# Filler matmuls ahead of the transposes of normalised tiles: none for three batches, one instead of two for two others

**Profile.** The page is one execution under the profiler, slowest core; times in us unless marked ns, Lnnn a source line. Parts: engine busy times, 40 slices in busy tenths (PEclk is TensorE's granted clock), DMA queues, the critical chain, the costliest instruction groups (busy, mean ns, idle before and its releaser), DMA issues.

```text
span 1148.7 us, 18796 instructions
## 1 busy us (share of the span) xinstructions
PE 1075.9 (94%) x6508; PEld 678.1 (59%) x6508; DVE 772.6 (67%) x1325; ACT 677.3 (59%) x1452; POOL 480.9 (42%) x431
## 2 busy tenths in 40 slices
PE   2699999999999999999999999999999998999896
PEld 1466666666666666777666666644344333554785
DVE  4587777777777777446665753378899983765433
ACT  2477777777777777334444442327777776666230
POOL 4376677666666666224432323130120121336333
PEclk9899999999999999999999999999999999999999
DMA  4321111111211111100100000341303022220000
GB/s 131 60 52 38 38 37 38 37 38 40 49 43 38 38 37 37 47 1 1 47 1 2 1 1 1 91 126 38 92 11 83 1 51 44 57 47 1 1 10 28
DMA packets 34283, 44.04 MB, mean 38 GB/s; under 512 B 10287, under 2 KB 16751, under 8 KB 34192
## 3 DMA queue, kind: packets, MB, share of 16 engines
q1 hardware_dynamic: 33184, 39.33, 14.7%
q0 software_dynamic: 1008, 3.53, 1.0%
HBM read 18.40 MB, written 7.66 MB: 23 GB/s over the span
## 4 chain that ended last, share of the span: by engine, by line
PE 79%; DVE 7%; issue 4%; ACT 4%; SPq 2%; POOL 2%; DMA 1%; POOLq 0%; DVEq 0%; ACTq 0%
PE out_bank L916 10%; PE pt_bank L905 10%; PE score_pair L898 10%; PE score_pair L1154 6%; PE out_bank L1098 6%; PE pt_bank L1077 3%; PE score_pair L1286 3%; PE proj_bank L885 2%; PE score_pair L945 2%; PE proj_bank L935 2%; PE score_pair L1054 2%; PE out_bank L962 2%; PE proj_bank L874 2%; PE proj_bank L879 2%; PE pt_bank L952 2%
## 5 line engine op out<-in xcount | busy, mean ns | idle before, releaser
L737 POOL TENSOR_TENSOR arena<-arena,rden 128x1024 f32<-128x1024 f32 x128 | 240.7, 1894 | 167.7 <-DVE rden L1501 167.7
L1566 DVE TENSOR_REDUCE nmax<-score_pair 128x2 f32<-128x1024 f32 (+1 forms) x160 | 179.6, 1134 | 34.5 <-PE score_pair L1058 19.4
L1316 ACT ACTIVATE arena<-score_pair,nmax 128x512 f32<-128x512 f32 x256 | 175.4, 698 | 1.6 <-DVE nmax L1497 0.8
L898 PE MATMUL score_pair<-k_turn,split 128*128 128x512 f32 x512 | 161.3, 427 | 15.0 <-DMA k_turn<-split 12.9
L1497 DVE TENSOR_REDUCE nmax<-score_pair 128x2 f32<-128x1024 f32 x128 | 153.1, 1217 | 14.9 <-PE score_pair L898 13.8
L905 PEld LDWEIGHTS pt_bank<-ident,arena 128*128 128x128 f32 x1024 | 117.6, 141 | 64.7 <-issue 47.3
L1389 ACT ACTIVATE arena<-pt_bank 128x512 f32<-128x512 f32 (+1 forms) x214 | 122.3, 597 | 46.9 <-PE proj_bank L1077 17.2
L905 PE MATMUL pt_bank<-ident,arena 128*128 128x128 f32 x1024 | 146.9, 276 | 1.0 <-ACT pt_sb L1320 0.7
L1504 DVE COPY pt_sb<-pt_bank 128x512 f32<-128x512 f32 x128 | 88.5, 691 | 83.1 <-PE pt_bank L905 82.9
L916 PE MATMUL out_bank<-pt_sb,v_sb 128*64 128x512 f32 x512 | 124.0, 605 | 0.0
L898 PEld LDWEIGHTS score_pair<-k_turn,split 128*128 128x128 f32 x512 | 86.2, 193 | 28.2 <-issue 14.4
(11 more groups left out here) (236 smaller groups left out, 1965.1 us busy)
## 6 DMA issues: line engine op xcount, KB each, us to landing
k_turn<-split SPq DMA_DIRECT2D x128, 128.0 KB, 2.3
split<-rows_q SPq DMA_DIRECT2D x96, 64.0 KB
rows_q<-dense SPq DMA_DIRECT2D x16, 256.0 KB, 2.0
k_turn<-rows_k SPq DMA_DIRECT2D x48, 64.0 KB
rows_k<-dense SPq DMA_DIRECT2D x8, 256.0 KB, 2.7
x<-in_x SPq DMA_DIRECT2D x4, 256.0 KB, 3.5
wo_sb<-in_L_xattn_wo POOLq DMA_DIRECT2D x2, 512.0 KB, 5.1
arena<-in_L_xattn_w POOLq DMA_DIRECT2D x1, 1024.0 KB, 6.3
```

The costliest lines, as they stand in the source:

```text
L737: nc.gpsimd.tensor_tensor(pair, pair, bcast(inverse, [P, 2, S]), ALU.mult).then_inc(deep_probs, 1)
L898: last = nc.tensor.matmul(score_bank[n % 4], q_pair[h][:, a, q * P:(q + 1) * P], kk[:, a, :], start=m == 0, stop=m == 1)
L1316: nc.scalar.activation(probs_deep[:, a, n, :], score_bank[n % 4], ACT.Exp, bias=nmax[:, a, n:n + 1], accum_out=den[:, a, n:n + 1]).then_in ...
L1566: nc.vector.reduce_max(dst, src, AX.X, negate=True).then_inc(top_ready, 1)
```

**Old kernel.**

| quantity | value |
|---|---|
| median of 3 runs | 1155.76 us (1155.74 to 1161.8) |
| profiled execution, its own time | 1150.51 us |
| profiled execution, span | 1148.7 us |
| TensorE busy | 1075.9 us (94%) |
| VectorE busy | 772.6 us (67%) |
| ScalarE busy | 677.3 us (59%) |
| GpSimd busy | 480.9 us (42%) |
| mean granted TensorE clock | 0.992 |
| share of TensorE in the chain that ended last | 79% |
| filler matmuls of this line in the trace (two records each) | 25, of which 13 stand ahead of an XT |

**Reference program.**

```python
qkv = x @ w_qkv + b_qkv
q, k, v = jnp.split(qkv, 3, axis=-1)
sa = mha(q, k, v) @ w_so + b_so
x = layer_norm(x + sa, ln_g, ln_b)          # self-attention 1
qc = x @ w_q + b_q
kc = y @ w_k + b_k
vc = y @ w_v + b_v
ca = mha(qc, kc, vc) @ w_co + b_co
x = layer_norm(x + ca, ln_g, ln_b)          # cross-attention 1
h = jax.nn.relu(x @ w1 + b1)
h = jax.nn.relu(h @ w2 + b2)
x = layer_norm(x + h @ w3 + b3, ln_g, ln_b) # last feed-forward
```

**Modification.** The number of fillers ahead of an XT was 1 for i = 0, 1, 2 and 2 for all others. Now it is 1 for i = 0 to 3 and for i = 7, and 0 for i = 4, 5 and 6. Nothing else is touched.

```diff
             if kind == "XT":
                 ring_fill(pe, kind, i)
-                pe_filler(ring_of(kind, i)[:, :], 1 if i < B - 1 else 2)
+                pe_filler(ring_of(kind, i)[:, :], 1 if i < B or i == 2 * B - 1 else 0)
                 pe.wait_ge(xn_ready, nrm(4 + i // B) + i % B + 1)
                 for q in range(QT):
                     last = nc.tensor.transpose(ring_of(kind, i)[:, q * P:(q + 1) * P], xn[:, i % B, q, :], ident[:, :])
                 last.then_inc(misc_full, 1)
```

**Estimate beforehand.** TensorE, 94% busy at full clock, was taken to bound the kernel. Gains of 0 + 1.82 + 1.82 + 1.3 + 0.86 = 5.8 us, cut to 5.3 for hand-overs, gave 1150.5 us, between 1147.5 and 1156.0.

**Outcome.** The kernel needs nearly the same time, 0.42% less.

| | median | lowest to highest | runs |
|---|---|---|---|
| before | 1157.1 us | 1151.0 to 1165.04 | 20 |
| after | 1152.79 us | 1146.99 to 1158.3 | 20 |

The ratio is 0.9958, with a 95% interval of 0.9939 to 0.9977: faster by 0.42%, or 4.9 us of 1157.1 (2.7 to 7.1 by the interval). The two medians themselves are 4.3 us apart.

A forecast was written before the change was run, and what follows sets the result against it.

The forecast's parts named there:

- Self-attention 1's last batch: Self-attention 1's last transposes: TensorE already waited 0.46 us for VectorE behind both fillers, so one filler less gains 0.
- Cross-attention 1's batches 0 and 1: Normalised tiles are ready before the fillers begin, so the transposes start earlier: 1.82 us off in each batch.
- Batch 2: Cross-attention 1: gain ends at about 1.3 us, because the last feed-forward's first matmul needs GpSimd's low half, finished at 1056.34.
- Batch 3: Cross-attention 1's last batch: two fillers take 1.72 us before the transposes, so one filler less gives 0.86 us.
- All behind moves up together: After the changed batches: the 5.8 us sum holds if everything behind shifts; some GpSimd hand-overs eat a little, leaving 5.3 us.
- The clock, the way to a slower kernel: Last stretches: a thinner stream drops the clock to 1.2 GHz, kernel ends near 1163 us; chance of slower 0.08.

**Why the prediction was right.**

**The main cause.** The kernel became faster because the fillers ahead of cross-attention 1's transposes stood on TensorE's in-order stream after the normalised tiles were already there, so that they cost their issue time: without them batches 0, 1 and 2 took 1.83, 1.78 and 1.14 us less, and the last batch, with one filler in place of two, 0.85 us less. Measured from self-attention 1's batch-2 transposes to the end, the traces are 201.58 us before and 195.99 after: 5.6 us less, against 4.9 us (2.7 to 7.1) by the timed runs. With eight fillers in place of two in the same three batches that cost became visible by itself: 5.14 us more in each batch, 0.86 us a filler, and the kernel 1.58% slower (1.13 to 2.02%).

**Self-attention 1's last batch: nothing.** The prediction gave 0, since TensorE had waited 0.46 us behind both fillers. The wait grew to 1.31 us, the transposes stayed 42.76 us behind those of the batch before (42.75 before the change), and with this batch and the last one changed alone they did the same.

**Cross-attention 1's batches 0 and 1: 1.82 us each.** The prediction read this off as the time from the first filler to the transposes, with the normalised tiles ready two microseconds earlier. It measured 1.83 and 1.78. In the changed kernel batch 0's tiles are still finished 1.94 us before the transposes start, so VectorE does not set that start.

**Batch 2: 1.3 us, capped by GpSimd.** The cap was foreseen and is there: the feed-forward's first matmul, which had followed the transposes directly, now waits 0.32 us for GpSimd's low half. The size was a little too large, 1.14 us measured. GpSimd's split ends at 1060.49 us (1059.22 + 1.27) and the matmul starts at 1060.76; this hand-over of 0.27 us was counted too small (the prediction left 0.17), and the split itself ends 0.06 us later behind batch 1's transposes than before. With one filler instead of none that wait was absent and the batch gained 0.83 us, so the cap acts on the last filler only.

**Batch 3: 0.86 us.** It measured 0.85, and 0.84 with the two ends changed alone.

**All behind moves up together.** The prediction took 0.5 us off its sum of 5.8 for hand-overs, without a row for that size. From the last transposes to the end it was 76.60 us before and after, so nothing was given back there; the sum came to 5.6 us, and the hand-over in batch 2 ate most of the missing 0.2. The forecast gain of 5.3 us lies between the 5.6 of the traces and the 4.9 of the timed runs, but the deduction that made it was too large.

**The clock, the way to a slower kernel.** It did not happen: the granted clock was 1.00 from 985 to 1075 us, and the mean granted clock of the 20 runs of the changed kernel was 0.982 to 0.992, against 0.984 to 0.990 in seven runs of the kernel before. The argument was that no idle time grows but the one in self-attention 1's last batch, to about 1.4 us. That one grew to 1.31 us, but the 0.32 us ahead of the feed-forward's first matmul came new, so the argument was incomplete, and it gave no reason why a wait of 1.31 us should leave the clock alone: that it did was seen and is not explained. The prediction put the price of a drop to 1.2 GHz at a kernel of 1163 us, which does not follow from its own terms: two losses of 8.90 us on 1150.5 make 1168. The danger was real, at fillers that the change keeps. With no filler ahead of any of the eight groups of transposes, TensorE waited 1.06 us ahead of self-attention 1's first ones, the clock fell to 0.50 right behind, and the one execution measured took 1204.67 us. The two places differ in what stands ahead of the transposes: at cross-attention 1's batches 0 to 2 nothing has to be waited for, so taking the fillers out adds no idle time ahead of them; in self-attention 1 the filler fills a wait that would otherwise be idle. The Trainium skill, page "TensorE: Matmul & The Clock Gate", section "What's actually happening", says that the default state is throttled and that activity releases the throttle; the fall to 0.50 behind the idle time agrees, but the 70 us at 0.50 that followed, in which TensorE was busy 99% of the time, do not. The kept 1.00 behind the changed kernel's 1.31 us shows that an idle time of this size need not bring a fall about.

**The spread.** The times of one kernel reach from 1151.0 to 1165.0 us, more than the change itself is worth, so only many runs or a stretch of the trace can show the change. The stretch was the sharper of the two. On which side of 0.5% the change would fall was close to chance, and the prediction gave the two sides nearly the same (0.43 to more, 0.49 to less): 5.6 us are 0.48% of 1157.1, and the interval of the timed runs reaches from 0.23 to 0.61%. The forecast time of 1150.5 us started from a median of 1155.76 us in three runs, which over 20 runs became 1157.1; that is 1.3 of the 2.3 us by which 1152.79 lies above it.

**What to carry to other kernels.**

A filler matmul is worth exactly what it replaces: ahead of a wait it is free and may hold the clock up, behind a wait that is over it costs its issue time. The row to look at is the instruction right behind it: idle time ahead of that one means that the filler hides in a wait, and none, with its input finished earlier, means that it stands on the path. Before taking a filler out of a wait, measure it: with the fillers of self-attention 1's four batches gone as well, the one execution measured took 51.6 us longer between that stage's first and last transposes.

**What the runs showed of the hardware that was not expected.**

**An idle time of 1.06 us was followed by 70 us at half clock.** In the kernel without any filler ahead of the transposes the clock was 0.50 from 860 to 930 us while TensorE was busy almost all the time (5.00 of 5.00 us between 865 and 870), and after a second wait of 1.06 us at 936 us it was 0.50 until 985. Yet 1.31 and 1.32 us of idle time in self-attention 1's last batch left it at 1.00 in two traces. And in the kernel with eight fillers it fell to 0.66 between 975 and 980 us behind two waits of 0.69 and 0.80 us, ahead of anything that had been changed, where the kernel before had the same two waits and kept 1.00. So the length of one idle time does not decide alone; what else does was not settled here.

**All of the 7.7 us by which the profiled execution after lay behind at self-attention 1's batch-2 transposes arose ahead of the first changed instruction.** Some 3.7 us were there at 756 us and 7.9 at self-attention 1's first transposes. TensorE's timeline where self-attention 1's scores begin, first before, then after:

```profile
752.27 0.61 PE L1054 MATMUL score_pair<-k_turn,split 32*128 32x512 f32 x4 [0.38 <-DVE lnb L1681]
```

```profile
755.96 0.92 PE L1054 MATMUL score_pair<-k_turn,split 32*128 32x512 f32 x4 [2.70 <-issue]
```

The windows view shows what followed, again before and after:

```profile
760.00:770.00 10.00, 10.00 (x31) 3.53 (x31) 8.66 (x9) 1.97 (x2) 2.97 (x4) 1.00 0.61 197
```

```profile
760.00:770.00 10.00, 10.00 (x20) 2.95 (x19) 5.82 (x6) 0.69 (x1) 1.77 (x2) 0.70 0.55 180
```

Of the six traces, the two with an idle time under 1 us there (0.38 and 0.89) kept a clock of 1.00 between 750 and 780 us, and the four with 2.70 to 3.58 us had 0.83 to 0.89. Self-attention 1's first transposes came at 845.2 and 845.5 us in the two, and between 852.2 and 854.4 in the four. It is the same code in all six, so this is a part of the kernel's spread from run to run; what TensorE waited for there the profile does not name, and it stays open.
